# Second expert layer: gate and up products three experts further ahead, gates spread over the routing chain

### What does this kernel compute?

```python
shared = silu(xf @ Sg) * (xf @ Su) @ Sd
probs = softmax(xf @ Wr)                  # 16 experts
topk_p, topk_i = top_k(probs, 2)
cw = zeros((T, 16)).at[arange(T)[:, None], topk_i].add(topk_p)
for wg, wu, wd, c in experts:             # F = 64 wide
    routed += (silu(xf @ wg) * (xf @ wu) @ wd) * c[:, None]
x = x + routed + shared
```

### Which lines change?

TensorE runs the gate and up products six experts ahead instead of three. Six gated buffers instead of four. ScalarE's silu and VectorE's gate both run five experts ahead of the weighting (before: silu three, gate two). In the routing chain VectorE emptied two banks, one in each round; now it empties five there, at five points, and a sixth behind the copy of the turned weights.

```diff
--- before.py
+++ after.py
@@ -1895,8 +1895,8 @@
     N = sh.PAIRS + 1
     RING, TOP = 2, 2
     LAST = 2
-    AHEAD = 3
-    WIDE, HIDS = 4, 3
+    AHEAD, GATED = 6, 5
+    WIDE, HIDS = 6, 3
     assert 2 * F == P and TT * 2 * E == P and TT * P == BANK
     with ExitStack() as ctx:
         def sb(name, shape, dt=F32):
@@ -2070,12 +2070,12 @@
             silu_of(0)
             silu_of(1)
             high(0)
-            for n in range(2, AHEAD + 1):
+            for n in range(2, GATED + 1):
                 silu_of(n)
             for n in range(1, N):
                 high(n)
-                if n + AHEAD < N:
-                    silu_of(n + AHEAD)
+                if n + GATED < N:
+                    silu_of(n + GATED)
 
         @block.vector
         def _(dve):
@@ -2126,7 +2126,7 @@
                 reduce(best, mark, ALU.max).then_inc(s_route, 1)
                 dve.wait_ge(s_route, c.up())
                 tt(pick[:, :, :], lower_first, each(best), ALU.is_equal).then_inc(s_route, 1)
-                gate(k)
+                gate(2 * k)
                 dve.wait_ge(s_route, c.up())
                 if k == 0:
                     tt(cw[:, :, :], prob[:, :, :], pick[:, :, :], ALU.mult).then_inc(s_route, 1)
@@ -2134,27 +2134,30 @@
                     nc.vector.scalar_tensor_tensor(out=left[:, :, :], in0=pick[:, :, :], scalar=-2.0,
                                                    in1=prob[:, :, :], op0=ALU.mult, op1=ALU.add).then_inc(s_route, 1)
                     c.up()
+                    gate(1)
                     dve.wait_ge(s_route, c.up())
                 else:
                     tt(mark[:, :, :], prob[:, :, :], pick[:, :, :], ALU.mult).then_inc(s_route, 1)
                     dve.wait_ge(s_route, c.up())
                     tt(cw[:, :, :], cw[:, :, :], mark[:, :, :], ALU.add).then_inc(s_route, 1)
+                    gate(3)
                     dve.wait_ge(s_route, c.up())
             nc.vector.tensor_copy(cw16[:, :, 0, :], cw[:, :, :]).then_inc(s_cw16, 1)
             dve.wait_ge(s_cw16, 1)
             tt(cw16[:, :, 1, :], cw[:, :, :], cw16[:, :, 0, :], ALU.subtract).then_inc(s_cw16, 1)
+            gate(4)
             dve.wait_ge(s_cwt, 1)
             nc.vector.tensor_copy(cwT[:, :], cbank[1][:, :].bitcast(F16)[:, 0:P]).then_inc(s_cwc, 1)
 
-            gate(TOP)
+            gate(GATED)
             for n in range(1, N):
 
                 dve.wait_ge(s_c, n)
                 dve.wait_ge(s_gated, n + 1)
                 x = gated[n % WIDE][:, :]
                 tt(x, cbank[n % RING][:, :], x, ALU.mult).then_inc(s_weighted, 1)
-                if n + 2 < N:
-                    gate(n + 2)
+                if n + GATED < N:
+                    gate(n + GATED)
             for n in range(N - LAST, N):
 
                 dve.wait_ge(s_lo, n)
```

### What did one profiled run look like?

The page is one execution under the profiler, slowest core; times in us unless marked ns, Lnnn a source line. Parts: engine busy times, 40 slices in busy tenths (PEclk is TensorE's granted clock), DMA queues, the critical chain, the costliest instruction groups (busy, mean ns, idle before and its releaser), DMA issues. The chain is left out here.

```text
span 618.0 us, 15468 instructions; the slowest of 8 cores (614.7 to 618.0 us)
## 1 busy us (share of the span) xinstructions
PE 591.8 (96%) x5602; PEld 361.3 (58%) x5602; DVE 453.0 (73%) x1084; ACT 456.2 (74%) x1308; POOL 299.4 (48%) x445
## 2 busy tenths in 40 slices
PE   7989999999999989899999999999999999999877
PEld 6533332442233355377777777778677777778635
DVE  3879999788888866867667676776767676666366
ACT  3889999889999975476776767665576767677434
POOL 1621224055344500366666565665767777663123
PEclk9999999999999999999999999999999999999889
DMA  7157421100000000000000001000000100000000
GB/s 172 40 128 229 111 55 27 29 2 2 1 2 2 2 2 13 26 3 1 3 1 2 2 2 36 2 1 2 2 3 5 23 19 2 1 2 3 2 0 18
DMA packets 19571, 15.08 MB, mean 24 GB/s; under 512 B 8052, under 2 KB 17015, under 8 KB 19368
## 3 DMA queue, kind: packets, MB, share of 16 engines
q1 hardware_dynamic: 19496, 14.09, 9.0%
HBM read 10.67 MB, written 0.26 MB: 18 GB/s over the span
## 5 line engine op out<-in xcount | busy, mean ns | idle before, releaser
L946 ACT ACTIVATE a_e<-a_score,a_neg_max 128x256 f32<-128x256 f32 (+1 forms) x416 | 188.8, 619 | 8.1 <-DVE a_neg_max L1052 7.9
L1847 DVE TENSOR_SCALAR_CACHE_REDUCE a_e<-a_score,mask_fill 128x577 f32<-128x577 f32 (+1 forms) x128 | 133.7, 1046 | 62.9 <-PE a_score L1624 62.8
L1052 DVE TENSOR_REDUCE a_neg_max<-a_score 128x2 f32<-128x512 f32 (+1 forms) x208 | 132.3, 677 | 21.8 <-PE a_score L780 21.2
L1791 POOL TENSOR_SCALAR a_e<-a_e,a_recip 128x1601 f32<-128x1601 f32 x64 | 102.2, 1608 | 91.5 <-DVE a_recip L1859 91.5
L946 ACT ACTIVATION_READ_ACCUMULATOR a_e<-a_score,a_neg_max 128x1 f32 (+1 forms) x416 | 131.1, 353 | 0.0
L1697 ACT ACTIVATE a_e<-a_e,a_least 128x1601 f32<-128x1601 f32 x64 | 103.5, 1620 | 2.3 <-DVE a_least L1854 2.3
L1690 ACT ACTIVATE a_eT<-a_bank 128x512 f32<-128x512 f32 (+1 forms) x160 | 77.3, 536 | 34.8 <-PE a_bank L1588 34.8
L1588 PE MATMUL a_bank<-ident,a_e 128*128 128x128 f32 (+1 forms) x832 | 98.9, 275 | 0.5 <-DVE v L1817 0.3
L1601 PE MATMUL a_bank<-a_eT,v 128*64 128x128 f32 (+1 forms) x1664 | 98.0, 275 | 0.7 <-DVE a_eT L1823 0.7
L1601 PEld LDWEIGHTS a_bank<-a_eT,v 128*64 128x64 f32 (+1 forms) x1664 | 90.2, 137 | 13.8 <-issue 12.7
L1588 PEld LDWEIGHTS a_bank<-ident,a_e 128*128 128x128 f32 (+1 forms) x832 | 91.0, 140 | 7.4 <-DVE v L1817 1.1
(11 more groups left out here) (257 smaller groups left out, 672.4 us busy)
## 6 DMA issues: line engine op xcount, KB each, us to landing
a_k_op<-a_k_parts SPq DMA_DIRECT2D x28, 100.1 KB, 2.2
a_mask_i<-in_mask_BxSxS_ik SPq DMA_DIRECT2D x3, 512.0 KB, 7.3
a_mask_i<-in_mask_BxSxS_ik SPq DMA_DIRECT2D x1, 1089.0 KB, 10.6
a_ctx_rows<-in_ctx SPq DMA_DIRECT2D x2, 512.0 KB
a_wkv_in<-in_L_xattn_Wkv SPq DMA_DIRECT2D x1, 1024.0 KB
a_mask_i<-in_mask_BxSxS_ik SPq DMA_DIRECT2D x1, 577.0 KB, 10.7
a_ctx_rows<-in_ctx SPq DMA_DIRECT2D x2, 256.0 KB, 5.4
a_wq_in<-in_L_xattn_Wq SPq DMA_DIRECT2D x1, 512.0 KB
```

The lines of the kernel that those rows point to most:

```text
L946: ex = nc.scalar.activation(e[n % SLOTS][0:r, i, :], score[w % SCORES][0:r, i % 2, :], ACT.Exp, bias=neg_max[n % SLOTS][0:r, i:i + 1], acc ...
L1052: nc.vector.tensor_reduce(neg_max[n % SLOTS][0:r, w % 2 * 2:w % 2 * 2 + 2], score[w % SCORES][0:r, :, :], AX.X, ALU.max, negate=True).then ...
L1791: nc.gpsimd.tensor_scalar(x, x, recip[u % SLOTS][:, 0:1], 1.0, ALU.mult, ALU.mult).then_inc(s_norm, 1)
L1847: nc.vector.tensor_scalar(e[u % SLOTS][:, w], taken(i, half), sh.mask_fill[:, b * QT + q:b * QT + q + 1], None, ALU.add, ALU.min, accum_ou ...
```

### How fast was the old version?

| | before |
|---|---|
| median of three runs | 620.27 us |
| span of the profiled execution, slowest core | 618.0 us |
| spans of the eight cores | 614.7 to 618.0 us |
| TensorE busy | 591.8 us (96%) |
| VectorE busy | 453.0 us (73%) |
| ScalarE busy | 456.2 us (74%) |
| GpSimd busy | 299.4 us (48%) |

### Faster or slower?

Change in run time: +0.46%.

The kernel takes 623.81 us after the change, the median of six runs, against 620.32 us for the kernel before. The medians are 3.5 us apart. The ratio of the fast runs (without one of 712.78 us after the change, in which one die ran at a lower clock) is 1.0046 (95% interval 1.003 to 1.0062): slower by about 2.9 us. The profiled execution has a span of 621.9 us on its slowest core, number 3, against 618.0 us.

A forecast was written before the change was run, and what follows sets the result against it. TensorE, nearly full from 600.4 us, delays the first weighting 3.6 us; three 2.6 us rounds, then 1.3, 3.6 and 1.9 us end it near 618.4 against 614.8. Predicted 624.2 us, range 622.0 to 626.2.

The forecast's parts named there:

- the circle: Last stage, ScalarE and VectorE: weighting, high part, silu and gate follow strictly, 2.6 us a round instead of 2.2, three rounds.
- the later start: Ahead of the first weighting: three pairs, 3.9 us, not hidden before the turning; it starts near 603.8, 3.6 us later.
- The additional gate: VectorE, ahead of the first weighting: one more gate, 0.68 us.
- the forecast's last step: From the weights turned near 602.7 us, past one more gate, to the first weighting near 603.8 us.
- What is left after the fourth weighting: Tail from 611.6 us: weighting and high part 1.3, GpSimd's three low parts 3.6, 28 down products 1.9, ending near 618.4.
- a fallen clock: TensorE idles more in the circle, so its clock may fall and stretch the tail by up to 1 us.
- The other way out: Last-stage rounds keep GpSimd's 1.2 us, removed pairs outweigh the later start: about 618.5 us; faster by over 0.2%, chance 0.06.

### Why was the prediction right?

**The main cause.** The change moved three gate-and-up pairs in front of the turning of the expert weights, which put the first weighting 3.9 us later (16.19 to 20.11 us into the layer, median of the cores). Behind the fourth weighting, with the pairs out of the way, 1.9 us of that came back. But 1.8 us more was lost in between, because ScalarE's silu and VectorE's gate were set to the same distance of five experts. That closed a circle of weighting, high part, silu, gate and next weighting, 2.47 us a round, where three rounds had taken 5.65 us together. With the silus alone put one expert further ahead, the layer took 32.40 us instead of 34.57 and the kernel 621.76 us, ratio 1.001 to the kernel before instead of 1.0046. So of the 3.8 us lost in the layer 2.2 us are the circle; 1.6 us are the later start that isn't earned back.

**The later start.** Forecast: the moved products aren't hidden by the routing chain, so the weights are turned near 602.7 us, about 3.3 us later, and with one more gate ahead of it the first weighting starts near 603.8, 3.6 us later in all. On the slowest core after the change they were turned at 602.64 us and the first weighting started at 603.47. The products in front were rightly the cause: when the weights were turned one pair and one down product sooner, the first weighting came 1.8 us sooner. The additional gate was not. The kernel before has a gate in the same place, and from the turning to the first weighting every core took 1.0 us before and after. So the forecast's last step is 0.3 us too long on the clock of the span, and nothing but the turning moved. Counted from the beginning of the layer it moved 3.9 us in the median, and 3.2 us between the quickest core of each kernel (15.72 and 18.94 us to the first weighting); the rest lies in the differences between the cores.

**The circle.** Forecast: 0.68 + 0.63 + 0.60 + 0.68 = 2.6 us a round for three rounds. Measured: 2.47 us, three times (7.41 us). The sum of the four durations was slightly too large, since in the rows an engine's next instruction starts before the recorded end of the one ahead of it: the silu started at 607.20, 0.54 us after the high part of 0.63 us. The forecast also took the rounds before the change at 2.2 us; the first three were 1.95, 1.51 and 2.19 us. Put into the kernel before by itself, the circle gave the same 2.47 us, for six rounds, 3.6 us more than these had taken, and that kernel took 4.0 us more, which is more than the whole change costs. Part of what its slowest core lost lies in the clock and not in the circle: the first weighting came 2.4 us later there than in the median, at a granted clock of 0.50, and the last 24 down products took 2.70 us at 0.56, where 28 take 1.89 at full clock.

**What is left after the fourth weighting.** Forecast: 6.8 us, made of weighting and high part, three low parts of 1.2 us on GpSimd and 28 down products. Measured: 7.05 us in the median, 7.83 us on the slowest core. The size was near. On core 0, which took 7.05 us, the path was the one forecast: three low parts one behind the other, then the last 28 down products, in 2.2 us. On the slowest core it was another one. There it left GpSimd after one low part and ran through TensorE, where the spreads of experts 7 and 8 stand behind down products:

```profile
610.00:613.00 3.00, 1.85 (x24) 1.16 (x21) 2.48 (x4) 1.65 (x4) 1.69 (x2) 1.00 0.00 0
613.00:617.00 4.00, 3.48 (x36) 3.48 (x37) 1.66 (x3) 1.30 (x3) 2.69 (x3) 0.61 0.00 0
```

These are stretches of the slowest core after the change: the granted clock (third number from the end) averaged 0.61 in the second, and 12 down products took 1.28 us where they take 0.67 at full clock, so they ran at half of it, the lower of its two levels. The forecast allowed up to 1 us for a fallen clock; this part was 0.8 us longer (7.83 - 7.05) than on the other seven cores. But the metric takes the slowest. The Trainium skill, "TensorE: Matmul & The Clock Gate", "What's actually happening", says that a gate sets TensorE's clock by how busy the array has been; here the fall came after a stretch with TensorE busy 1.85 us of 3.00. The busy time of that stretch alone doesn't tell which core falls: core 1 of the same run, whose fourth weighting came 0.4 us sooner, was busy 1.41 us of 3.00 and kept 1.00. Why core 3 fell and core 1 didn't stays open.

```profile
610.00:613.00 3.00, 1.41 (x16) 0.90 (x16) 2.32 (x4) 1.82 (x3) 1.69 (x3) 1.00 0.00 0
613.00:617.00 4.00, 3.78 (x56) 3.14 (x56) 2.67 (x4) 1.26 (x2) 2.25 (x3) 1.00 0.00 0
```

**The sum.** 624.2 us was forecast and 623.81 us measured. The two costs, the late turning and the circle, are those of the forecast; that the sum came so near is in part luck. On the slowest core the layer was 4.6 us longer than on the slowest core before, and 0.7 us of that was made up because it began sooner, which stood in no term of the forecast; the gate that wasn't an additional one and the fallen clock worked against each other. The other way out, that the rounds would keep GpSimd's pace of 1.2 us and the change win 1.8 us, had two faults. The circle held, and even with it taken out the rounds are not 1.2 us apart: they were 1.95, 1.5 and 1.8 us. In the first two TensorE's last two pairs still stand between the spreads; in the third the gate of the last expert waits for GpSimd to have read the buffer that it writes. With the circle out and the weights turned earlier the kernel took 620.72 us, level with before (ratio 1.0001). So running the products further ahead won nothing in any form that was tried. The layer is still 0.7 us longer there (31.45 against 30.78 us): the first weighting comes 1.9 us later than before, the rounds take 0.7 us more, nearly all of it in the first (3.02 us against 1.95, as the second spread now stands behind two pairs and a down product), and 1.9 us comes back in the rest.

### What carries over to other kernels?

When two engines hand a buffer back and forth, keep the engine that produces at least one item further ahead than the one that consumes (silu six and gate five here, silu three and gate two before); at equal distances each waited for the other once a round, and the round became the sum of all its steps (2.47 us here against TensorE's 2.19). Work moved ahead of a serial step is free only as far as its engine was idle there: here 3.9 us of products (six times 0.65) went into TensorE's queue, and the step behind which everything else starts came 3.9 us later in the median, 3.2 us on the quickest core. Look for such a circle by reading, for each engine, in which order its own queue takes item n and item n + k: busy times don't show it, and were the same to 0.5% before and after.

### What was not expected of the hardware?

In the routing chain a 128x64 step of VectorE that takes 0.22 us took much longer when it met GpSimd's first low part. Before, with its start and duration:

```profile
594.51 1.16 POOL L1965 TENSOR_TENSOR f_hid<-f_gated,f_hid 128x512 f16<-128x512 f32 x1 [5.09 <-ACT f_hid L2068]
...
594.58 1.16 DVE L2124 TENSOR_TENSOR f_mark<-f_mark,order 128x64 f32<-128x64 f32 x1
```

After:

```profile
593.87 1.15 POOL L1965 TENSOR_TENSOR f_hid<-f_gated,f_hid 128x512 f16<-128x512 f32 x1 [5.15 <-ACT f_hid L2068]
...
594.16 0.94 DVE L2122 TENSOR_TENSOR f_mark<-f_left,f_best 128x64 f32<-128x64 f32 x1
```

In both it ends within 0.1 us of the end of GpSimd's instruction (595.74 against 595.67 us; 595.10 against 595.02 us). The Trainium skill, "SBUF — State Buffer", "SBUF: two separate sides", says that VectorE, reading two operands from SBUF, and GpSimd, when its instruction reads SBUF, share a pair of ports and that whichever starts first keeps it for its whole instruction. By that rule, the trace agrees. A gate reads one operand from PSUM and kept its 0.68 us beside GpSimd: before, at 604.28 us, inside the low part that started at 603.59 and took 1.16. After the change the held step started 0.29 us into GpSimd's instruction instead of 0.07, and took 0.94 us instead of 1.16.

The time of the layer also depends on the core: ahead of the first weighting it took 15.72 to 16.67 us on the eight cores before and 18.94 to 20.63 us after. The quickest core after (18.94 us) had a granted clock of 1.00 from 585 to 605 us. The slowest had one of 0.84 between 590 and 595 us and 0.82 between 595 and 600, where core 0, 0.9 us quicker to the first weighting, had 1.00 in both. The clock isn't all of it: before the change two cores with 1.00 from 585 to 605 us took 15.72 and 16.51 us.
